# Graph attention: the mask of missing edges made by ScalarE between its copies instead of by GpSimd

**Profile.** How to read it: one execution, slowest core, us unless ns; L and a number is a source line. 1 busy time by engine, 2 the same in 40 slices (tenths; PEclk the granted TensorE clock), 3 DMA queues, 4 the chain that set the end, 5 groups by cost and what they waited for, 6 DMA issues and landing times.

```text
span 2916.4 us, 51416 instructions
## 1 busy us (share of the span) xinstructions
PE 1981.2 (68%) x9382; PEld 1211.3 (42%) x9382; DVE 2112.0 (72%) x7954; ACT 997.0 (34%) x2818; POOL 1857.6 (64%) x1661
## 2 busy tenths in 40 slices
PE   3566666666776666667766676676667777767666
PEld 1233334333443333234433343344344455555555
DVE  4677777777777777577777777777777556677775
ACT  1333333333333333333333333333333222333233
POOL 5477777777777776177777777777777334454443
PEclk8777777777667777976777767767876888888888
DMA  2555555555554554355555555555555112111120
GB/s 81 162 151 149 146 149 149 152 149 147 145 153 143 149 146 130 130 147 153 154 152 148 151 152 149 152 152 154 150 149 144 49 48 82 65 73 71 63 89 30
DMA packets 219101, 372.50 MB, mean 128 GB/s; under 512 B 71182, under 2 KB 139634, under 8 KB 215922
## 3 DMA queue, kind: packets, MB, share of 16 engines
q0 software_dynamic: 75264, 205.62, 25.2%
q1 hardware_dynamic: 143783, 166.23, 17.7%
HBM read 313.28 MB, written 58.39 MB: 127 GB/s over the span
## 4 chain that ended last, share of the span: by engine, by line
DMA 27%; DVE 21%; issue 14%; ACT 13%; PE 12%; SPq 8%; DVEq 3%; POOL 2%; ACTq 1%; POOLq 0%
DMA rel_row<-rel_tab 25%; ACT arena L638 7%; DVE junk L914 5%; PE psum_main L1344 5%; DVE arena L897 4%; SPq L372 3%; DVE arena L1076 3%; SPq L387 3%; ACT csb L627 2%; DVEq L288 2%; DVE arena L1100 2%; PE scat L1369 2%; ACT arena L633 2%; PE psum_main L1358 2%; ACT arena L703 1%
## 5 line engine op out<-in xcount | busy, mean ns | idle before, releaser
L543 POOL DMA_INDIRECT arena<-A_tab,idx_st x1568 | 1520.9, 970 | 610.6 <-issue 473.9
L1209 PE MATMUL psum_main<-bwin,oht 126*128 126x256 bf16 x1568 | 362.3, 335 | 637.8 <-DVE arena L897 310.9
L1220 PE MATMUL scat<-arena,oh 128*42 128x129 f32 x3136 | 697.8, 404 | 20.9 <-ACT arena L638 20.4
L1220 PEld LDWEIGHTS scat<-arena,oh 128*42 128x42 f32 x3136 | 519.3, 180 | 201.5 <-issue 159.4
L897 DVE TENSOR_TENSOR arena<-arena,psum_main 128x512 f32<-128x512 f32 x784 | 531.6, 678 | 17.4 <-DMA arena<-A_tab,idx_st 17.4
L638 ACT ACTIVATE arena<-arena 128x128 f32<-128x128 f32 x1568 | 501.0, 391 | 36.2
L579 POOL TENSOR_SCALAR arena<-arena 125x896 bf16<-125x896 f32 (+1 forms) x50 | 279.0, 5594 | 350.1 <-DMA arena<-C_tab 350.1
L1209 PEld LDWEIGHTS psum_main<-bwin,oht 126*128 126x128 bf16 x1568 | 105.4, 104 | 831.3 <-DVE arena L897 486.0
L633 ACT ACTIVATE arena<-lg,attb 128x4 f32<-128x4 f32 x392 | 117.9, 301 | 910.1 <-DVE junk L914 910.1
L937 DVE TENSOR_SCALAR arena<-iota_c,keys 128x392 bf16<-128x392 bf16 x1176 | 398.2, 339 | 0.0
L914 DVE SCALAR_TENSOR_TENSOR junk<-arena,psum_main 128x128 bf16<-128x128 f32 x1568 | 382.3, 280 | 6.9
(11 more groups left out here) (203 smaller groups left out, 1799.0 us busy)
## 6 DMA issues: line engine op xcount, KB each, us to landing
rel_row<-rel_tab SPq DMA_DIRECT2D x196, 252.0 KB
C_tab<-csb SPq DMA_DIRECT2D x196, 196.0 KB
arena<-C_tab SPq DMA_DIRECT2D x25, 1531.2 KB
arena<-A_tab,idx_st POOLq DMA_INDIRECT x1568
bwin<-B_tab SPq DMA_DIRECT2D x588, 21.0 KB
B_tab<-arena SPq DMA_DIRECT2D x52, 192.0 KB, 1.9
A_tab<-arena SPq DMA_DIRECT2D x52, 128.0 KB, 1.7
idx_st<-in_idx SPq DMA_DIRECT2D x196, 4.0 KB
```

The costliest lines, as they stand in the source:

```text
L543: gp.indirect_dma_start(arow[:, u, t, :], None, A_tab, bass.IndirectOffsetOnAxis(ap=idx_st[:, u, t:t + 1], axis=0)).then_inc(gathered[u][t ...
L1209: ins = mm(bank[q][:, place:place + 2 * D], oht[:, u, t * P:(t + 1) * P], bwin[:, u, :], start=True, stop=True)
L1220: ins = mm(scat[u][0:WIN, 0:D + 1], oh[:, u, t, :], relu[:, u, t, :], start=(t == 0), stop=(t == TG - 1))
```

**Old kernel.**

| what | value |
| --- | --- |
| time, median of 3 (lowest to highest) | 2907.0 us (2905.54 to 2914.24) |
| the profiled execution: its own time / its span | 2918.23 us / 2916.4 us |
| busy, of the whole span: PE, DVE, ACT, POOL | 68%, 72%, 34%, 64% |
| mask, GpSimd L579 | 50 instructions, 279.0 us busy, 350.1 us idle before them, on the load of the counts |
| copies back, ScalarE L709 | 175 instructions, 92.0 us busy, mean 526 ns |
| exponents' products, VectorE L1076 | 75 instructions, 156.0 us busy, mean 2108 ns |

**Reference program.**

```python
s = jnp.sum(q[dst] * k[src], axis=-1)
m = jax.ops.segment_max(s, dst, num_segments=n)
e = jnp.exp(s - m[dst])
denom = jax.ops.segment_sum(e, dst, num_segments=n)
w = e / denom[dst]
agg = jax.ops.segment_sum(w[:, None] * v[src], dst, num_segments=n)
deg = jax.ops.segment_sum(jnp.ones_like(s), dst, num_segments=n)
v_out = jnp.where(deg[:, None] > 0, agg, v)
return jax.nn.relu(v_out @ Wl + bl)
```

**Change tried.** ScalarE makes the mask as relu(1e33 - 1e33 x count), in four pieces of up to 896 columns, instead of GpSimd in two. The pieces of block b+2 stand behind the first four copies back of block b. VectorE waits for each piece by itself.

```diff
+HIDE = 1.0e33
...
+        big_c = sb("big_c", [P, 1])
...
-            for b in range(NB):
-                pool.wait_ge(cnt_ld[b % 2], 16 * (b // 2 + 1))
-                pool.nop(nofuse=True)
-                if b >= 2:
-                    pool.wait_ge(s_min, 4 * (b - 1))
-                    pool.nop(nofuse=True)
-                for c0, c1 in ((0, 2 * SC), (2 * SC, NC)):
-                    gp.tensor_scalar(mask[:, b % 2, c0:c1], cnt[:, b % 2, c0:c1], 0.0, BIG / 2,
-                                     ALU.is_equal, ALU.mult).then_inc(mask_done, 1)
...
+            def hide(b, i):
+                j, n = PAIRSC[i]
+                if i == 0:
+                    act.wait_ge(cnt_ld[b % 2], 16 * (b // 2 + 1))
+                    act.nop(nofuse=True)
+                    if b >= 2:
+                        act.wait_ge(s_min, 4 * (b - 1))
+                        act.nop(nofuse=True)
+                here = slice(j * SC, (j + n) * SC)
+                nc.scalar.activation(mask[:, b % 2, here], cnt[:, b % 2, here], ACT.Relu, scale=-HIDE,
+                                     bias=big_c[0:BLK, :]).then_inc(mask_done, 1)
+
+            for b in range(2):
+                for i in range(4):
+                    hide(b, i)
             for k in range(len(EXP_PARTS)):
                 exponents(0, k)
             for b in range(NB):
                 for j in range(TURNS):
                     back(b, j)
+                    if b + 2 < NB and j < 4:
+                        hide(b + 2, j)
                     if b + 1 < NB and j >= TURNS - len(EXP_PARTS):
                         exponents(b + 1, j - (TURNS - len(EXP_PARTS)))
...
+            v_.memset(big_c[:, :], HIDE)
...
             def lowest(b, i):
                 j, n = PAIRSC[i]
-                if i < 2:
-                    v.wait_ge(mask_done, 2 * b + i + 1)
-                    v.nop(nofuse=True)
+                v.wait_ge(mask_done, 4 * b + i + 1)
+                v.nop(nofuse=True)
```

**Predicted.** The attention ring was to be bound by ScalarE waiting for the counts: 14.5 + 1.0 + 0.6 + 11.4 + 2.2 = 29.7 us a block against 22.9. That adds 156 us over 23 blocks, plus about 4: 3067 us, range 3015 to 3130.

**Effect.** Run time went up by 4.8%.

The kernel after the change takes 3049.06 us (median of 4, 3046.63 to 3059.24), against 2910.43 us for the kernel before (median of 4): a ratio of 1.0482, 95% interval 1.0463 to 1.0500, or 139 us more. The profiled execution took 3046.63 us with a span of 3044.8 us.

The account below looks back on a forecast made before the run.

Parts of the forecast that it names:

- The transfer: Load of counts for block b+2, issued when block b's products finish: 14.5 us until landing, which ScalarE must wait out.
- The mask piece 1.0 us and the copy 0.6: On ScalarE in each block, after the transfer: 1.0 us for the mask piece, about 0.6 for the second copy back.
- From the gather to the end of the products 11.4 us: In each attention block, TensorE's gather through to the end of VectorE's products, as in the undisturbed block: 11.4 us.
- 2.2 for TensorE starting slow after its idle time: TensorE in each block: about 2.2 us, as four matmuls took 3.32 us after 6.65 us idle against 1.67.
- The block at 29.7 us: New attention block period, summed from its terms: 29.7 us against 22.9, 6.8 more in each of 23 blocks, 156 us.
- The start: Before the first exponents: masks of the first two blocks, made ahead, add about 4 us.
- the other side: Counts already there when ScalarE reaches its piece: only freed VectorE shows, kernel ends near 2760 us; chance of faster 0.05.
- The short block behind it (16.5 us): Undisturbed attention blocks near 16.5 us, assumed for the faster case that ends near 2760 us.

**Why the prediction was right.**

The main cause of the 139 us: ScalarE executes in its own order, and the change puts, right behind the first copy back of every block, a mask piece that needs counts whose load is issued only when that block's products are done and lands 14.4 us later on average. ScalarE waits 15.1 us in every block, the second copy comes late by that, TensorE's gather waits up to 13.5 us for it, and the block grows from 22.9 to 30.2 us. The 30.2 are the 15.1 us of a block in which nothing waits and no GpSimd mask runs, and the 15.1 us of waiting; the 7.8 us that GpSimd's mask had cost are gained, and lost again in the wait. Three measurements show it. The wait alone, put into the kernel before with the mask left on GpSimd, gave 3058.4 us, ratio 1.0470, beside 1.0482 for the whole change. With a third buffer of counts, so that the load runs a block ahead and all else of the change stays, the kernel took 2710.4 us, and with the pieces issued one block later 2710.3 us. And when the transfer was made 7.6 us shorter (loads of 128 in place of 125 partitions), the block became 7.8 us shorter, 22.4 us.

The prediction was 3067 us, 3015 to 3130, slower. Point by point:

- The transfer takes 14.5 us from the end of the products, and ScalarE has to wait it out: right. Measured from the products' end to the mask piece: 13.9 to 15.1 us, 14.4 on average.
- The mask piece 1.0 us and the copy 0.6 ahead of the gather: right, 1.04 us, and the copy's end 1.5 us after the piece's start. The other pieces are hidden; with all four on ScalarE but the load a block ahead the block takes 15.07 us, and with no mask at all 15.05 us.
- From the gather to the end of the products 11.4 us, and 2.2 for TensorE starting slow after its idle time: 13.6 in all, a little short. Measured 2713.33 - 2699.30 = 14.0 us in one block. After 13.43 us idle the gather took 2.06 us where it takes 1.05, and four scores 3.19 where they take 1.67.
- The block at 29.7 us: measured 30.2, so 7.3 us more than before and not 6.8. The 22.9 it was set against is the mean of blocks that took about 17 and about 28 us by turns, which the prediction doesn't say; over 23 blocks the mean is what counts.
- The start, put at 4 us slower for masks made ahead of the first exponents: the step that failed. From the first load of counts to the first exponents it is 67.1 us in place of 81.8. The new mask work is there (6.81 us on ScalarE for two blocks) and costs nothing visible. Before, GpSimd made the first two masks while the layer norm ahead of the attention ran, and held it up: one addition on VectorE (L998) that alone takes 0.68 us took 7.57, TensorE waited for it, and two copies on ScalarE waited 6.86 and 7.66 us for TensorE, where none waits over 2.65 now. With the mask left out of the kernel before the stretch took 67.2 us too. The contention was counted for the blocks and not for the stretch before them.
- The stretch before the attention, left out of the sum since the change doesn't touch it, was 18.8 us shorter in the profiled execution. Why is open. Against the profiled difference of 128.4 us, 160 had been forecast; the two stretches ahead of the blocks make 18.8 and 18.7 us less, the blocks 161.9 in place of 156 us, 5.9 more. So the blocks, where the mechanism acts, were forecast within 4%, and most of the error lies ahead of them.
- The price of the other side, 2760 us if the counts were already there: the mechanism is right and the gain larger, 2710 us. The short block behind it (16.5 us) has TensorE at the lower of its two levels for a part: four scores that take 1.67 us took 2.73 at 2629.32 us. With TensorE busy 94% the granted clock is 1.00 and the block 15.07 us.

Nothing of the gain was unreal. VectorE was freed by 6.3 us of busy time a block. It was freed in a stage that then waited for something else.

**What to carry to other kernels.**

Moving work from an engine beside the ring (the chain of engines that sets a block's length) to one that is in it moves its waits too: before an instruction is put into an engine's order, compare when its input lands with the time of its place, not only its length with the engine's idle time. Here 3.8 us of work fitted into the gaps at no cost, and one wait of 15 us did not; the same work one block later, or one more buffer, turned 5% slower into 7% faster. An engine that waits beside the ring hides the length of a transfer that nobody has looked at, and here that length had a cheap cure of its own.

**What the runs showed of the hardware.**

While GpSimd ran the longer of its two mask instructions (125x2240, 7.76 us), some VectorE operations lasted until it ended. One case, in the kernel before, where GpSimd's pair of instructions ends at 2610.17 and the VectorE operation at 2610.24:

```profile
2598.27 11.90 POOL L579 TENSOR_SCALAR arena<-arena 125x896 bf16<-125x896 f32 x2 [17.54 <-DMA arena<-C_tab]
...
2602.70 7.54 DVE L1091 TENSOR_SCALAR kept<-xT,none 125x128 f32<-125x128 f32 x1
```

This is no slowing by a factor: whenever such an operation started, its end kept a fixed distance from the end of GpSimd's instruction. The 125x128 operation with two SBUF inputs (L1100 of the kernel before) started during that instruction in 9 of 25 blocks and took 6.3 to 6.7 us, ending 0.36 us ahead of GpSimd's end each time, against 0.29 us in the other 16. The 11 products (L1076) that started during it took 6.0 to 7.6 us and ended 0.54 us behind it, against 1.2 to 1.3 us alone. The minimum, with one input in PSUM and one in SBUF, took 1090 ns either way. During the shorter mask instruction (125x896) such operations were held up by at most 0.8 us, and one addition with two SBUF inputs ran through it undisturbed. The Trainium skill, GPSIMD Engine Reference, section 1. Specifications, says that GpSimd shares its SBUF interfaces with VectorE and contends with VectorE's instructions that have two SBUF inputs or run in a 2-port mode. The trace agrees for the operations with two SBUF inputs and for the minimum. The operation in the lines above has one SBUF input and a scalar; whether it ran in a 2-port mode no run here shows.

The length of the counts' transfer hung on the number of partitions. 1531 KB into 125 partitions took 14.4 us on average, 1568 KB into 128 partitions 6.8 us (6.5 us, the median, from issue to landing). While such a transfer ran, the DMA queue q1 took 29.0% of 16 engines' time in the kernel before (2602.5 to 2616.5 us), and 69.7% with 128 partitions (2615.1 to 2621.5 us). The Trainium skill, DMA: Bandwidth & Descriptors, section Why a DMA increments its semaphore by 16 and not by 1, says that a DMA uses the largest number of engines up to 16 that divides its slowest dimension. By that rule it would be 5 of 16 for 125, which is 31%, and the trace agrees with that share. The time fell by a factor of 2.1 and not of 16 / 5 = 3.2; what bounds the wider transfer wasn't tried.

Left open: the stretch ahead of the first load of counts, whose work is the same in all kernels, ended at 2251.0, 2252.0, 2258.3 and 2259.8 us in the four profiled kernels whose mask is ScalarE's, and at 2269.8, 2270.5 and 2272.4 us in the three where the attention's GpSimd part was there or replaced by one clearing. In total times it shows as well: with the mask left out 2724.1 us, with the mask on ScalarE and a third buffer 2710.4, at the same length of a block. Each of these is one profiled execution, and no run tells what in the programs makes the difference.
